# Perceiver attention on one core: turned blocks sent through DRAM, with a reordered VectorE stream and setup

### Which function is being tuned?

```python
x    = layernorm(x_ctx, gamma_media, beta_media)            # (8, 1601, 512)
lat  = layernorm(_layernorm(x_latents), gamma_lat, beta_lat) # (8, 64, 512)
kv   = concat(x, lat * kv_gate)
q, k, v = lat @ Wq, kv @ Wk, kv @ Wv
attn = softmax(mask(q * SCALE @ k.T))
x    = x_latents + (attn @ v) @ Wout
x    = x + self_attention(_layernorm(x))
x    = x + shared_expert_and_top2_of_8_experts(_layernorm(x))
```

### What does the change do?

A turned block is written to a DRAM tensor in one transfer, and read back in four, one for each group of 32 destination partitions. The source buffer is free once the write has landed. SP issues all of it; POOL issues none. The media buffers are now three of three tiles, two in `probs` and one in `pack`. DVE's order changes: the statistics of tiles 6 to 12 all stand ahead of the fourth block of probabilities, `u_lo(b, 0, 1)` stands behind six tiles and not nine, and the four `q_lo` stand together behind tile 8. In the setup, the two normalisations of the latents become one (with the variance of the second worked out from the first), gamma and beta of the latents are applied as per-partition columns by ACT, `wk` is loaded ahead of the media, and the first `q_keyspace` stands ahead of the last two products of the latent keys.

```diff
-    TURN = ONE_DMA * NB * NB
+    TURN = ONE_DMA * NB
...
-        def send_media(queue, b, g):
-            k, n = GROUPS[g][0], len(GROUPS[g])
-            queue.wait_ge(s_tx, MT * b + k + n)
-            s = turn_slot(k)
-            for a in range(NB):
-                m = n if GROUPS[g][-1] < FULL or a < REMB else n - 1
-                for c in range(NB):
-                    queue.dma_start(xT[Q * c:Q * c + Q, a, k:k + m, :, :].rearrange("p k t j -> p k (t j)"),
-                                 xturn[Q * a:Q * a + Q, s:s + m, c, :, :].rearrange("p s t j -> p s (t j)")).then_inc(s_xt[g], ONE_DMA)
+            def write_media(b, g):
+                k, n = GROUPS[g][0], len(GROUPS[g])
+                sp.wait_ge(s_tx, MT * b + k + n)
+                if b > 0:
+                    sp.wait_ge(s_xt[g], TURN * b)
+                sp.dma_start(x_out[g].rearrange("a j c r -> (a j) (c r)"), turned(g).rearrange("p c s t j -> p (c s t j)")).then_inc(s_xu[g], ONE_DMA)
+            def read_media(b, g):
+                k, n = GROUPS[g][0], len(GROUPS[g])
+                sp.wait_ge(s_xu[g], ONE_DMA * (b + 1))
+                if b > 0:
+                    sp.wait_ge(s_sim, NC * NT * b)
+                for c in range(NB):
+                    sp.dma_start(xT[Q * c:Q * c + Q, :, k:k + n, :, :].rearrange("p a k t j -> p a (k t j)"),
+                                 x_out[g][:, :, c, :].rearrange("a j r -> j a r")).then_inc(s_xt[g], ONE_DMA)
+            def write_probs(b, t):
+                sp.wait_ge(s_tp, NT * b + t + 1)
...
+                sp.dma_start(p_out[t].rearrange("a j c r -> (a j) (c r)"), pturn.rearrange("p c k j -> p (c k j)")).then_inc(s_pu[t], ONE_DMA)
+            def read_probs(b, t):
+                sp.wait_ge(s_pu[t], ONE_DMA * (b + 1))
...
+                for c in range(NB):
+                    sp.dma_start(pT[t // 2][Q * c:Q * c + Q, t % 2, :, :, :].rearrange("p a k j -> p a (k j)"),
+                                 p_out[t][:, :, c, :].rearrange("a j r -> j a r")).then_inc(s_pt[t], ONE_DMA)
...
-                for a in range(NB):
-                    for c in range(NB):
-                        sp.dma_start(pT[t // 2][Q * c:Q * c + Q, t % 2, a, :, :], pturn[Q * a:Q * a + Q, c, :, :]).then_inc(s_pt[t], ONE_DMA)
...
-                for t in range(NT):
-                    send_probs(b, t)
-                if b < B - 1:
-                    sp.wait_ge(s_sim, NC * NT * (b + 1))
-                    for g in range(0, len(GROUPS), 2):
-                        send_media(sp, b + 1, g)
+                for t in range(NT - 1):
+                    write_probs(b, t)
+                    read_probs(b, t)
+                write_probs(b, NT - 1)
+                if b < B - 1:
+                    write_media(b + 1, 0)
+                read_probs(b, NT - 1)
+                if b < B - 1:
+                    for g in range(1, len(GROUPS)):
+                        write_media(b + 1, g)
+                        read_media(b + 1, g - 1)
+                    read_media(b + 1, len(GROUPS) - 1)
...
             def turn_media(b, k):
-                if k >= 6:
-                    dve.wait_ge(s_xt[0 if k == 6 else 1 if k < 10 else 2], TURN * (b + 1))
+                if k in (7, 10):
+                    dve.wait_ge(s_xu[0 if k == 7 else 1], ONE_DMA * (b + 1))
...
             def turn_probs(b, t):
                 if n > 0:
-                    dve.wait_ge(s_pt[(t - 1) % NT], TURN * (b + 1 if t > 0 else b))
+                    dve.wait_ge(s_pu[(t - 1) % NT], ONE_DMA * (b + 1 if t > 0 else b))
...
-                    media_stats(b + 1, range(6, 9))
+                    media_stats(b + 1, range(8, MT))
+                    media_var(b + 1, 1)
                 probs_lo(b, 3)
                 turn_probs(b, 3)
                 if not last:
-                    prepare(b + 1, range(0, 2))
-                    q_lo(b + 1, 0)
-                    q_lo(b + 1, 1)
-                    media_stats(b + 1, range(9, MT))
-                    media_var(b + 1, 1)
-                    prepare(b + 1, range(2, 4))
-                    q_lo(b + 1, 2)
-                    q_lo(b + 1, 3)
-                    prepare(b + 1, range(4, 5))
+                    prepare(b + 1, range(0, 5))
                 u_lo(b, 0, 0)
                 if not last:
-                    prepare(b + 1, range(5, 9))
+                    prepare(b + 1, range(5, 6))
                 u_lo(b, 0, 1)
                 if not last:
+                    prepare(b + 1, range(6, 9))
+                    for dt in range(DT):
+                        q_lo(b + 1, dt)
                     prepare(b + 1, range(9, MT))
...
             for t in range(NT):
-                f32_product([*pu, *pv][t][:], lambda dt: wkN[:, dt, t * P:(t + 1) * P], lambda dt: latT2[:, dt, :]).then_inc(s_kp, 1)
-            pe.wait_ge(s_wkl, 1)
-            pe.wait_ge(s_qtl, NT)
-            q_keyspace(0)
+                if t == 2:
+                    pe.wait_ge(s_wkl, 1)
+                    pe.wait_ge(s_lpl, NT)
+                    q_keyspace(0)
+                f32_product([*pu, *pv][t][:], lambda dt: wkN[:, dt, t * P:(t + 1) * P], lambda dt: latT2[:, dt, :]).then_inc(s_lp, 1)
```

More of the change, by code:

```diff
@@ L98, in perceiver_kernel @@
         pturn = xres[:].rearrange("p t d -> p (t d)")[:, 0:KT * P].rearrange("p (c k j) -> p c k j", c=NB, k=KT)
-        xturn = probs[:].rearrange("p a b -> p (a b)")[:, 0:RING * D].rearrange("p (s c t j) -> p s c t j", s=RING, c=NB, t=DT)
+        xturn = [probs[:].rearrange("p a b -> p (a b)")[:, i * 3 * D:(i + 1) * 3 * D] for i in range(2)] + [pack[:, 0:3 * D]]
         mask_u8 = sb("mask_u8", [P, KP], U8)
@@ L113, in perceiver_kernel @@
         bm_col = sb("beta_media_col", [P, DT], F32)
+        gl_col = sb("gamma_lat_col", [P, DT], F32)
+        bl_col = sb("beta_lat_col", [P, DT], F32)
+        glg_col = sb("gated_gamma_lat_col", [P, DT], F32)
+        blg_col = sb("gated_beta_lat_col", [P, DT], F32)
         gm_mean = sb("gamma_media_col_by_width", [P, DT], F32)
@@ L153, in split_slot, with turned @@
             return (MT * b + k) % NSLOT
-        def turn_slot(k):
-            return (k + RING - 1) % RING
+        def turned(g):
+            n = len(GROUPS[g])
+            return xturn[g % 3][:, 0:n * D].rearrange("p (c s t j) -> p c s t j", c=NB, s=n, t=DT)
         def rows(k):
@@ L190, in perceiver_kernel @@
         s_xt = [sem(f"media_cols_ready{g}") for g in range(len(GROUPS))]
+        s_xu = [sem(f"media_sent{g}") for g in range(len(GROUPS))]
         s_qn = sem("q_now_ready")
@@ L196, in perceiver_kernel @@
         s_pt = [sem(f"probs_cols_ready{t}") for t in range(NT)]
+        s_pu = [sem(f"probs_sent{t}") for t in range(NT)]
         s_u, s_uh, s_ul = sem("u_product"), sem("u_hi"), sem("u_lo")
@@ L202, in perceiver_kernel @@
         block = first_half.enter_context(nc.Block())
-        def send_media(queue, b, g):
-            k, n = GROUPS[g][0], len(GROUPS[g])
-            queue.wait_ge(s_tx, MT * b + k + n)
-            s = turn_slot(k)
-            for a in range(NB):
-                m = n if GROUPS[g][-1] < FULL or a < REMB else n - 1
-                for c in range(NB):
-                    queue.dma_start(xT[Q * c:Q * c + Q, a, k:k + m, :, :].rearrange("p k t j -> p k (t j)"),
-                                 xturn[Q * a:Q * a + Q, s:s + m, c, :, :].rearrange("p s t j -> p s (t j)")).then_inc(s_xt[g], ONE_DMA)
+        x_out = [nc.dram_tensor(f"media_turned{g}", (NB, Q, NB, len(ks) * (D // NB)), F32, kind="Internal").ap() for g, ks in enumerate(GROUPS)]
@@ L215, in _ @@
+        p_out = [nc.dram_tensor(f"probs_turned{t}", (NB, Q, NB, KT * Q), F32, kind="Internal").ap() for t in range(NT)]
         @block.sync
         def _(sp):
+            def write_media(b, g):
[14 more added lines that the diff above has]
+                sp.wait_ge(s_tp, NT * b + t + 1)
+                if b > 0:
+                    sp.wait_ge(s_pt[t], TURN * b)
+                sp.dma_start(p_out[t].rearrange("a j c r -> (a j) (c r)"), pturn.rearrange("p c k j -> p (c k j)")).then_inc(s_pu[t], ONE_DMA)
+            def read_probs(b, t):
+                sp.wait_ge(s_pu[t], ONE_DMA * (b + 1))
+                if b > 0:
+                    sp.wait_ge(s_v, 2 * (b - 1) + t // 2 + 1)
+                elif t == 0:
+                    sp.wait_ge(s_lp, 2 * NT)
+                elif t == 2:
+                    sp.wait_ge(s_wvl, 1)
+                for c in range(NB):
+                    sp.dma_start(pT[t // 2][Q * c:Q * c + Q, t % 2, :, :, :].rearrange("p a k j -> p a (k j)"),
+                                 p_out[t][:, :, c, :].rearrange("a j r -> j a r")).then_inc(s_pt[t], ONE_DMA)
@@ L244, in _ @@
             sp.dma_start(mask_u8[:, 0:F], mask[0:1, :].broadcast_to((P, F))).then_inc(s_mk, 16)
-            for g in range(0, len(GROUPS), 2):
-                send_media(sp, 0, g)
+            write_media(0, 0)
+            for g in range(1, len(GROUPS)):
```

(150 more changed lines are left out.)

49 lines of the change are left out of this document (17 added, 32 removed).

### What did one profiled run look like?

One profiled execution on the slowest core, in us unless ns is written; L12 is line 12 of the kernel. 1 busy time (PEld: TensorE's weight loads), 2 busy tenths in 40 slices (PEclk: granted clock), 3 DMA queues, 4 the chain that ended last, 5 costly groups with the idle time before them and its releaser, 6 DMA issues. The chain is left out here.

```text
span 1451.9 us, 24017 instructions
## 1 busy us (share of the span) xinstructions
PE 1131.2 (78%) x9332; PEld 785.7 (54%) x9333; DVE 801.2 (55%) x1681; ACT 547.1 (38%) x725; POOL 258.2 (18%) x421
## 2 busy tenths in 40 slices
PE   2869688669658768658678778777899779987997
PEld 1435564555545555446466466465544557665765
DVE  7644734654654563662663663523677766626662
ACT  3412322433332331332342342322435656626561
POOL 3610131051051041023032032000002111111010
PEclk8989889879879879888889889888899989999999
DMA  5331242234233334234235233222146666416630
GB/s 206 113 112 36 72 121 88 67 91 130 63 94 121 74 86 132 64 76 154 51 81 162 52 80 94 52 80 116 32 173 261 234 234 233 173 61 235 231 118 31
DMA packets 95799, 169.91 MB, mean 117 GB/s; under 512 B 20478, under 2 KB 65534, under 8 KB 86462
## 3 DMA queue, kind: packets, MB, share of 16 engines
q1 hardware_dynamic: 73936, 128.93, 27.7%
q10 hardware_dynamic: 13214, 25.88, 5.3%
q0 software_dynamic: 8528, 13.39, 3.4%
HBM read 110.97 MB, written 1.05 MB: 77 GB/s over the span
## 5 line engine op out<-in xcount | busy, mean ns | idle before, releaser
L739 PE MATMUL p_u<-probs_t,media_slots 128*128 128x256 f16 (+1 forms) x832 | 243.9, 293 | 131.1 <-issue 76.1
L740 PE MATMUL p_u<-probs_t,media_slots 128*128 128x256 f16 (+1 forms) x832 | 243.3, 292 | 0.0
L741 PE MATMUL p_u<-probs_t,media_slots 128*128 128x256 f16 (+1 forms) x832 | 242.8, 292 | 0.0
L739 PE MATMUL p_sim<-media_cols,q_keyspace 128*128 128x384 f16 (+3 forms) x640 | 192.2, 310 | 60.8 <-DMA media_cols<-probs 26.6
L740 PE MATMUL p_sim<-media_cols,q_keyspace 128*128 128x384 f16 (+3 forms) x640 | 192.1, 310 | 0.0
L1204 DVE SCALAR_TENSOR_TENSOR weights_split<-w_f,weights_split 128x512 f16<-128x512 f32 x288 | 178.5, 686 | 22.4 <-ACT weights_split L1101 21.7
L741 PE MATMUL p_sim<-media_cols,q_keyspace 128*128 128x384 f16 (+3 forms) x640 | 189.0, 308 | 0.0
L739 PEld LDWEIGHTS p_u<-probs_t,media_slots 128*128 128x128 f16 (+1 forms) x832 | 86.6, 104 | 153.2 <-issue 134.9
L550 DVE CUSTOM_DVE_ANT_0 probs<-p_sim,mask_bias 128x384 f32<-128x384 f32 (+2 forms) x128 | 73.3, 573 | 149.4 <-PE p_sim L741 149.4
L355 ACT ACTIVATE probs<-probs,minus_row_max 128x1696 f32<-128x1696 f32 x32 | 54.7, 1709 | 268.1 <-DVE minus_row_max L559 268.1
L323 ACT ACTIVATE media_slots<-media_slots,rstd 128x512 f16<-128x512 f32 (+1 forms) x104 | 88.6, 865 | 176.2 <-DVE media_slots L499 174.2
(11 more groups left out here) (261 smaller groups left out, 2198.4 us busy)
## 6 DMA issues: line engine op xcount, KB each, us to landing
w_f<-w SPq DMA_DIRECT2D x72, 1024.0 KB, 5.5
probs_t<-residual SPq DMA_DIRECT2D x512, 56.0 KB, 2.0
media_slots<-ctx ACTq DMA_DIRECT2D x5, 3072.0 KB, 12.6
media_cols<-probs POOLq DMA_DIRECT2D x256, 48.0 KB, 1.9
media_cols<-probs SPq DMA_DIRECT2D x224, 48.0 KB, 2.0
media_slots<-ctx SPq DMA_DIRECT2D x3, 1024.0 KB, 15.0
media_slots<-ctx ACTq DMA_DIRECT2D x1, 2560.0 KB, 12.9
residual<-x SPq DMA_DIRECT2D x2, 1024.0 KB, 5.6
```

The source lines that it names most:

```text
L739: pe.matmul(out_, lhs[0], rhs[0], start=first, stop=False)
L740: pe.matmul(out_, lhs[0], rhs[1], start=False, stop=False)
L741: return pe.matmul(out_, lhs[1], rhs[0], start=False, stop=last)
```

### How long did it take before?

| | |
|---|---|
| time, median of 3 runs | 1450.51 us (1443.76 to 1452.62) |
| time of the profiled execution | 1453.84 us |
| its span | 1451.9 us |
| PE busy | 1131.2 us (78%) |
| DVE busy | 801.2 us (55%) |
| ACT busy | 547.1 us (38%) |
| POOL busy | 258.2 us (18%) |
| granted TensorE clock, mean | 0.888 |
| DMA moved | 169.91 MB in 95799 packets, 117 GB/s over the span |

### What was expected?

PE was taken to set the pace in attention. Some 125 us from `u_cols` and issue waits over eight batches, 10 setup and 10 clock, less 15 new waits, made 130 us: 1320 us, range 1255 to 1390 us.

### Did it help?

Change in run time: -12.5%.

The kernel after takes 1268.43 us (median; 1266.05 to 1272.18) where the kernel before took 1450.51 us: a ratio of 0.8754, 95% interval 0.8722 to 0.8785, or 182 us less. The span of its profiled execution is 1267.9 us, and 1451.9 us before.

A forecast was written before the change was run, and what follows sets the result against it.

The forecast's parts named there:

- the early release: Transport of turned blocks: one large write frees the source, an 896 KB block in about 5 us.
- VectorE's waits for its buffers: DVE's ring waits, 7.0 us each for media tiles and 3.6 us for the probabilities' block, should all but vanish.
- The order: In DVE's stream `u_lo` stands earlier, a second help against the `u_cols` waits; no size of its own.
- the waits for `u_cols`: PE in attention, as `p_u` and `p_v`: 85 of 98.2 us in about seven batches should go.
- the wait called issue: PE once per batch, 8.5 us, taken as `attend` waiting for probabilities' transfers: 25 of 59.4 us should go.
- The wait for the media columns: PE in attention: 26.6 us stay, since the columns still come through two legs after the last tile.
- The write: First leg of a turned block: 896 KB should be free in about 5 us.
- both legs: Write and read back through DRAM: the block on the other side after about 11 us, an estimate.
- The setup: Before the first scores: PE's 16.4 us wait should shrink by about 10 us, as `q_lo` comes earlier.
- New waits in the rounds of scores: Between VectorE and PE: may take back 15 us.
- the clock: A fuller PE should be granted the higher clock a little more often, some 10 us.
- The way to a slower time: Two legs landing 10 us later, `attend` waiting twice per batch: about 1510 us; chance of slower 0.06.

### Why the time came out within the range, and what was wrong on the way

**The main cause.** In the kernel before, one queue issued the 16 transfers of a block one after the other, 0.59 us each, so that a block took about 10 us to be sent and everything that hung on it stood still: VectorE for its buffer, TensorE for the data, and the media behind the probabilities in the same queue (a media tile that was transposed at 512.1 us was issued at 521.1 us). The change makes it one write of 0.34 us and four reads that take 1.7 us to issue. Three runs show that it is this that brings most of the 182 us, and neither the path through DRAM nor the early release nor the new buffers. With the four reads made 16 on the same queue, and nothing else changed, the kernel took 1410.88 us instead of 1268.43 us. With those 16 issued half by SP and half by POOL it took 1266.42 us, though a read of the probabilities landed no sooner after its issue (2.2 and 2.4 us, and 1.9 us on the one queue). And with the old transfers between partitions, without DRAM, with the old ring and the old late release, but split over the two queues, it took 1276.6 us, against 1450.39 us with the same kernel's old split, in which the probabilities went by SP alone and each media group by one of the two.

The Trainium skill, page "DMA: Bandwidth & Descriptors", section "Issuing engines are not separate DMA queues", says that issuing from several engines saves only the time that a sequencer takes to initiate a transfer, which is usually small beside the transfer. The first half agrees with the runs, the second does not hold here: 16 issues took 7 to 10 us where one transfer of 56 KB landed in 2.0 us, and for the sixteen reads the second queue was worth 144 us.

**The early release.** The prediction held that VectorE's waits for its buffers all but vanish because one large write frees the source. The waits did vanish, 177.5 us of VectorE's waits for DMA in the attention part before and none after. But the early release is not what removed them. With VectorE's transposes held back until the reads had landed, the kernel took 1289.48 us: that costs 21 us, and of the 80.9 us of wait for the probabilities' buffer 21.0 us come back. The prediction read the length of the waits from the rows and did not ask what the transfers spend it on: each landed 2.0 us after its issue, so that most of a block's 11.6 us had to be the issues themselves, of which the page shows no busy time on SP. That the forecast for these waits came near is in part luck: it was right that they go, and wrong about what ends them.

**The order.** That `u_lo` stands earlier in VectorE's stream was named as a second help for the waits for `u_cols`. With the new order and setup alone the kernel took 1450.39 us, no gain: the `u_cols` waits fell by 70 us, and the waits for the probabilities and the media columns rose by as much, since all hang on the same queue. On top of the new transport the order is worth about 10 us (1278.89 us without it).

**The terms of the sum.** The forecast was 1320 us, 130 us less than before. The waits for `u_cols` and the wait called issue were to give 125 us in the attention part and gave 113.9 us (99.7 to 4.3, and 76.1 to 57.6). The wait for the media columns was to stay at 26.6 us and is 26.0 us. The write was put at about 5 us and landed in 3.6 us; both legs were put at 11 us and took 9.7 us from the transpose's end to the start of the product. The setup was to give 10 us of the 16.4 us that TensorE waited for VectorE before the first scores, and gave 14.0 us: that wait is gone, one of 7.9 us for the query copies of POOL is new, and TensorE's first product starts at 11.74 us instead of 15.42 us. Two things make up most of the 52 us by which the time came out lower than 1320 us. New waits in the rounds of scores were to take back 15 us; none came, and the 17.8 us that TensorE had waited there for VectorE went too. They had hung on the same queue: at 484.2 us, for example, TensorE goes on after 2.1 us, behind the row maximum that VectorE took at 483.5 us, after a transpose that had started 3.1 us late for the transfers; with the old transport put back into the kernel after they were 18.1 us. With the new transport a round of VectorE fell from 13.6 to 10.4 us. And the clock, put at 10 us, gave 33.3 us: the same 5400 matmuls were busy 690.5 us at a mean granted clock of 0.86 and 657.2 us at 0.94. After a wait of 8.3 us, for example, TensorE ran at 0.50 (1.2 GHz) in the 4.3 us that followed, where it had been at 1.00 (2.4 GHz) ahead of the wait and was so again later; its products followed each other every 0.21 us and then every 0.11 us, so that the pause cost more than its own length. That the fuller stream is what raised the clock is read from these rows and was not tested by itself.

**The way to a slower time.** A time of about 1510 us was forecast for the case that the two legs, in order on one queue, land 10 us later than the 16 transfers. They land 2 us sooner (9.7 us against 11.6 us, from 483.5 to 495.1 us in the trace of before). The fear was right of the queue, though: with 16 reads instead of four behind the write on that queue 142 of the 182 us are lost.

**What stays open.** The setup was not run alone; its 14.0 us are read from the traces (10.5 us with the old transport). The kernel before with nothing changed but a second queue for each block was not run, so what that is worth without the new order and setup is not shown. Nor is it shown how much of the gain comes from the probabilities and how much from the media, since every run that changed the transport changed both. A split of the four reads over two queues was not tried.

### What carries over to other kernels?

Count the transfers that one queue issues in a round and multiply them by the duration of the issue in the queue's timeline before anything is read from the time to landing: 16 x 0.59 us was most of VectorE's 13.6 us round, while the profile showed 2.0 us to landing and a DMA share of 0.31. Fewer, larger transfers and a second issuing queue were worth nearly the same here (1268.43 us, and 1276.6 us without DRAM), and the detour's traffic (57.67 MB written to DRAM where there had been 1.05 MB) took none of it back that shows. Before an order is changed to remove a wait, ask what else hangs on the same queue: a wait that is only moved changes its name and not the time.

### What did the runs show of the hardware that was not expected?

The issue of a transfer on SP's queue took 0.59 us (median) for 32 partitions of SBUF to 32 partitions of SBUF, 0.42 us from DRAM to 32 partitions, for the 56 KB of the sixteen reads as for the 224 KB of the four, and 0.34 us for the write of 896 KB from 128 partitions. In these runs it differs with the kind of transfer and does not grow with its bytes. POOL's issues took 0.545 us between partitions before, a little less than SP's, and 0.496 us for reads from DRAM, a little more than SP's. The DMA engines had room on average: their mean share in the attention part rose from 0.31 to 0.63, at 186 instead of 85 GB/s, and the expert weights' 1024 KB landed in 5.4 us as before (5.5 us).
